# A graph layer and a routed feed-forward layer: other orders of work within a round of the graph stage, one round fewer of lag, and a norm moved ahead of relus

### What is the reference?

```python
def gnn(x):                       # x: layernorm of the input
    h = layer_norm(x, gamma, beta)
    agg = einsum('bij,bjh->bih', adj, h)
    return x + relu(agg @ W_rel + b_rel + h @ W_root)

def ffn(x):                       # x: layernorm of x1
    top, idx = top_k(x @ Wg.T + bg, 2)            # 8 experts
    p = softmax(top)
    return sum(p[e] * (relu(x @ W1[e].T + b1[e]) @ W2[e].T + b2[e]) for e in idx)

x1 = x + gnn(layernorm(x))
out = x1 + ffn(layernorm(x1))
```

### What does the change do?

The lags of `x1`, its statistics and the parts behind it (turn, gate, top, place, scatter) fall by one, so that the stage has one round fewer. TensorE's `rel_root` becomes two parts, with the root product one round later, and the turn of the normalized rows now ends the round of the group before. VectorE's parts are put in another order: the codes, buckets and places of older groups now stand at the head of a round, and parts that depend on each other stand apart. In the extra steps ScalarE's `norm` of the step after next now precedes the relus, and ahead of the first step the order of its four instructions changes.

```diff
-        A_LAG = 4
+        A_LAG = 3
 # GpSimd
-                if runs(t, c, 4, GROUPS):
-                    scatter(t, c - 4)
+                if runs(t, c, 3, GROUPS):
+                    scatter(t, c - 3)
 # ScalarE, graph stage
             def step(t, c):
-                if runs(t, c, 1, GROUPS):
-                    rel_out(t, c - 1)
                 if runs(t, c, 0, GROUPS):
...
                     hT_out(t, c)
-                if c == 0:
-                    skip_x(t, c)
                 if runs(t, c, -1, GROUPS):
                     norm_x(t, c + 1)
-                if runs(t, c, 2, GROUPS):
-                    x1T_out(t, c - 2)
-                if c >= 0 and runs(t, c, -1, GROUPS):
                     skip_x(t, c + 1)
-                x_too, y_too = runs(t, c, -2, GROUPS), runs(t, c, 2, GROUPS)
+                if runs(t, c, 1, GROUPS):
+                    x1T_out(t, c - 1)
+                if runs(t, c, 0, GROUPS):
+                    rel_out(t, c)
+                x_too, y_too = runs(t, c, -2, GROUPS), runs(t, c, 1, GROUPS)
                 if x_too or y_too:
                     roots(t, c, x_too, y_too)
 # ScalarE, passes
+                if extra(t, c) is not None and runs(t, c, -2, STEPS):
+                    norm(t, c + 2)
                 if runs(t, c, 0, STEPS):
                     relu_a(t, c)
-                if extra(t, c) is None and runs(t, c, -1, STEPS):
-                    xT_out(t, c + 1)
-                if runs(t, c, -2, STEPS):
-                    norm(t, c + 2)
-
-            for s in range(2):
-                norm(0, s)
+                if extra(t, c) is None:
+                    if runs(t, c, -1, STEPS):
+                        xT_out(t, c + 1)
+                    if runs(t, c, -2, STEPS):
+                        norm(t, c + 2)
+
+            norm(0, 0)
+            xT_out(0, 0)
             exps(0, 0)
-            xT_out(0, 0)
+            norm(0, 1)
 # VectorE, graph stage
-                x_too, y_too = runs(t, c, -1, GROUPS), runs(t, c, 3, GROUPS)
-                x_next, y_now = runs(t, c, -2, GROUPS), runs(t, c, 2, GROUPS)
-                first = c <= 1
-                if not first:
-                    now(x_stats, -2)
+                x_too, y_too = runs(t, c, -1, GROUPS), runs(t, c, 2, GROUPS)
+                x_next, y_now = runs(t, c, -2, GROUPS), runs(t, c, 1, GROUPS)
                 if x_too or y_too:
                     recip(t, c, x_too, y_too)
-                now(x1, 2)
+                now(codes, 3)
                 if x_too or y_too:
                     shifts(t, c, x_too, y_too)
-                if first:
-                    now(x_stats, -2)
-                if c == -1:
-                    split_bias()
-                if y_too:
-                    score_mul(t, c)
-                if isinstance(t, int) and c == 0:
+                now(buckets, 3)
+                now(x_stats, -2)
+                if c == 0:
...
+                now(place, 3)
+                if y_too:
+                    score_mul(t, c)
+                now(place_int, 3)
+                if y_too:
+                    score_add(t, c)
+                now(x1, 1)
+                now(x_aggr, -2)
+                now(y_stats, 1)
+                now(top, 2)
+                now(y_aggr, 1)
+                now(find, 2)
+                if y_too:
+                    meta_norm(t, c)
+                if x_next or y_now:
+                    vars_(t, c, x_next, y_now)
+                now(meta_gate, 2)
+                if c == -1:
+                    split_bias()
+                if c == 1:
+
                     dve.wait_ge(gate_mean_done, 1)
...
-                now(y_stats, 2)
-                if y_too:
-                    score_add(t, c)
-                    meta_norm(t, c)
-                now(x_aggr, -2)
-                now(top, 3)
-                now(y_aggr, 2)
-                now(find, 3)
-                now(place, 4)
-                if x_next or y_now:
-                    vars_(t, c, x_next, y_now)
-                now(meta_gate, 3)
-                now(place_int, 4)
-                now(codes, 3)
-                now(buckets, 3)
 # TensorE, graph stage
-            def rel_root(t, c):
+            def rel(t, c):
...
+            def root(t, c):
+                g, p = num(t, c), c % 2
                 at_least(pe, x1_ready, g - 1)
...
-                now(turn_n, 0)
+                now(rank_after, 4)
+                now(turn_x1, 2)
+                now(root, 1)
+                now(gate, 2)
                 now(conv, 1)
-                now(rank_after, 5)
-                now(rank, 4)
-                now(turn_x1, 2)
-                now(rel_root, 0)
+                now(rank, 3)
+                now(rel, 0)
...
-                now(gate, 2)
+                now(turn_n, -1)
```

More of the change, by code:

```diff
@@ L798, in vars_ @@
                 if y_too:
-                    dve.wait_ge(ymv_done, i - 1)
+                    dve.wait_ge(ymv_done, i)
                 at_least(dve, root_ready, i + 2)
@@ L837, in score_mul @@
                 i = num(t, c)
-                dve.wait_ge(gate_done, i - 2)
+                dve.wait_ge(gate_done, i - 1)
                 nc.vector.tensor_tensor(score_m[:, :, :], ps_gate[:, 0:GB * E].rearrange("p (b e) -> p b e", b=GB),
@@ L842, in score_add @@
             def score_add(t, c):
-                dve.wait_ge(scored, num(t, c) - 2)
+                dve.wait_ge(scored, num(t, c) - 1)
                 nc.vector.tensor_tensor(score[:, :, :], score_m[:, :, :], b_gate_s[:, :].unsqueeze(1).to_broadcast([P, GB, E]),
@@ L847, in meta_norm @@
             def meta_norm(t, c):
-                i, r = num(t, c), (c - 3) % RING
+                i, r = num(t, c), (c - 2) % RING
                 dve.wait_ge(scale_ready, i + 2)
```

### Where does the old version spend its time?

How to read it: one execution, slowest core, us unless ns; L and a number is a source line. 1 busy time by engine, 2 the same in 40 slices (tenths; PEclk the granted TensorE clock), 3 DMA queues, 4 the chain that set the end, 5 groups by cost and what they waited for, 6 DMA issues and landing times.

```text
span 757.7 us, 24887 instructions
## 1 busy us (share of the span) xinstructions
PE 715.5 (94%) x6299; PEld 689.9 (91%) x6299; DVE 627.5 (83%) x3837; ACT 440.9 (58%) x1477; POOL 451.2 (60%) x556
## 2 busy tenths in 40 slices
PE   5999999997389999999999999999999999999995
PEld 3999999997179999999999999999999999999994
DVE  4799999999958788888888888888888888876663
ACT  5999999994044444444544444444444444445884
POOL 4077777777655555555555555555566766754775
PEclk8999999999599999999999999999999999999998
DMA  5355555531421412123144433434652325361563
GB/s 150 99 152 152 162 150 151 152 109 57 138 68 54 130 53 84 53 86 110 37 134 129 157 102 98 144 100 130 210 171 72 97 66 159 114 216 43 95 126 30
DMA packets 46356, 86.02 MB, mean 114 GB/s; under 512 B 11024, under 2 KB 14864, under 8 KB 46272
## 3 DMA queue, kind: packets, MB, share of 16 engines
q1 hardware_dynamic: 29232, 55.47, 25.6%
q0 software_dynamic: 17040, 29.60, 14.1%
HBM read 183.28 MB, written 18.94 MB: 267 GB/s over the span
## 4 chain that ended last, share of the span: by engine, by line
PE 70%; DVE 18%; issue 4%; POOL 3%; ACT 2%; DMA 1%; POOLq 0%; SPq 0%; DVEq 0%; ACTq 0%
PE bank L1342 18%; PE bank L1319 18%; PE bank L1351 15%; PE bank L1327 15%; PE bank L1305 3%; DVE ystat L784 3%; POOL routed_rows L561 2%; DVE xstat L769 2%; DVE rows_s L833 2%; DVE which L863 2%; DVE top L856 1%; DVE hot L886 1%; DVE mv L791 1%; DVE mv L777 1%; ACT xl_s L661 1%
## 5 line engine op out<-in xcount | busy, mean ns | idle before, releaser
L726 ACT ACTIVATE h_a<-bank,w1a 128x128 f32<-128x128 f32 x512 | 146.5, 369 | 247.2 <-PE bank L1319 247.2
L594 POOL DMA_INDIRECT out_rows<-y_s,xin x128 | 126.1, 986 | 159.8 <-DVE y_s L1147 152.2
L1155 DVE TENSOR_SCALAR h_b<-bank,w1b 128x128 f32<-128x128 f32 x512 | 144.1, 344 | 26.6 <-PE bank L1327 25.8
L561 POOL DMA_INDIRECT routed_rows<-rows_s,place_i x128 | 124.7, 974 | 67.1 <-issue 42.1
L577 POOL DMA_INDIRECT xin<-routed_rows,place_in x128 | 124.4, 972 | 44.7 <-issue 44.7
L1342 PE MATMUL bank<-w2a,h_a 128*128 128x128 f32 x1024 | 135.8, 276 | 4.0 <-issue 3.8
L1319 PE MATMUL bank<-xT,w1a 128*128 128x128 f32 x1024 | 135.4, 275 | 1.1 <-ACT xT L736 1.1
L1351 PE MATMUL bank<-w2b,h_b 128*128 128x128 f32 x1024 | 135.3, 275 | 0.0
L1327 PE MATMUL bank<-xT,w1b 128*128 128x128 f32 x1024 | 135.3, 275 | 0.0
L1342 PEld LDWEIGHTS bank<-w2a,h_a 128*128 128x128 f32 x1024 | 124.6, 192 | 5.0 <-issue 4.6
L1319 PEld LDWEIGHTS bank<-xT,w1a 128*128 128x128 f32 x1024 | 124.6, 192 | 1.3 <-ACT xT L736 1.3
(11 more groups left out here) (161 smaller groups left out, 1283.2 us busy)
## 6 DMA issues: line engine op xcount, KB each, us to landing
w2a<-in_w SPq DMA_DIRECT2D x128, 320.0 KB
w2b<-in_w SPq DMA_DIRECT2D x128, 320.0 KB
w1a<-in_w SPq DMA_DIRECT2D x128, 258.0 KB
w1b<-in_w SPq DMA_DIRECT2D x128, 258.0 KB
x_in<-in_x SPq DMA_DIRECT2D x32, 256.0 KB
adj_in<-in_adj SPq DMA_DIRECT2D x32, 256.0 KB
w2x<-in_w SPq DMA_DIRECT2D x7, 320.0 KB, 3.8
routed_rows<-rows_s,place_i POOLq DMA_INDIRECT x128
```

The costliest lines, as they stand in the source:

```text
L561: pool.indirect_dma_start(out=routed, out_offset=bass.IndirectOffsetOnAxis(ap=place_i[:, r, b:b + 1], axis=0), in_=rows_s[:, r, b, :].bitc ...
L594: pool.indirect_dma_start(out=out, out_offset=bass.IndirectOffsetOnAxis(ap=xin[:, r, META_ID:META_ID + 1].bitcast(I32), axis=0), in_=y_s[: ...
L726: last = nc.scalar.activation(h_a[:, p, k * P:(k + 1) * P], ps_ha[p][:, k * P:(k + 1) * P], ACT.Relu, bias=b1[:, H + k:H + k + 1])
L1155: last = nc.vector.tensor_scalar(h_b[:, p, k * P:(k + 1) * P], ps_hb[p][:, k * P:(k + 1) * P], w1b_s[p][:, H + k:H + k + 1], 0.0, ALU.add, ...
```

### How fast was the old version?

| what | value |
|---|---|
| time of three runs, median | 757.98 us |
| the profiled execution's own time | 759.48 us |
| its span in the trace | 757.7 us |
| mean granted TensorE clock | 0.976 of full speed |
| busy over the span: PE, DVE, ACT, POOL | 94%, 83%, 58%, 60% |
| busy from 100 to 140 us, inside the graph stage: PE, DVE, ACT, POOL | 38.97, 39.69, 37.58, 28.91 of 40 us |
| busy from 700 to 740 us, inside the extra steps for the most part: PE, DVE, ACT, POOL | 40.00, 26.40, 33.78, 29.89 of 40 us |
| chain that ended last, share of the span | PE 70%, DVE 18%, issue 4%, POOL 3%, ACT 2% |

### What was expected?

It took the first place plus GpSimd's 128 scatters to bound the graph stage, and TensorE the last 27 steps. 758.0 - 8 (earlier scatters) - 1 (shorter rounds) - 2 (norm ahead of relus) = 747 us, 80% range 742 to 753.

### Faster or slower?

The edit saved 1.2% of the run time.

The changed kernel takes 749.16 us, median of 4 runs (747.02 to 750.47); the kernel before took 759.13 us in the same comparison (757.25 to 761.27, 4 runs). The ratio is 0.9879, 95% interval 0.9852 to 0.9907: faster by 1.2%, some 9.2 us (the two medians differ by 10.0 us). The spans of the two profiled executions are 757.7 and 748.7 us.

What follows compares the result with a forecast made beforehand.

Steps and rivals of the forecast that it cites:

- the graph stage was to bring 9 us: Graph stage: scatters starting near 30 us end about 8 us earlier, plus 1 us for slightly shorter rounds.
- the passes were to bring 2 us: Last 27 steps: the norm ahead of the relus takes away TensorE's wait for yn, counted as 2 us.
- The end of the stage as the first place plus the scatters' own time: Graph stage, GpSimd's queue: 128 scatters at 1.27 us follow the first place, so an earlier start ends them about 8 us earlier.
- two rows that do not show it: Graph stage: waits for places end near 178 us, scatters then run back to back to 203.99; only 4.7 us lost.
- Rounds 0.1 us shorter: Graph stage: separating dependent neighbours and ScalarE's 0.27 us wait for coef shorten a round some 0.1 us, counted as 1 us.
- 2 us from the extra steps: Last 27 steps: the early norm removes the turn's 0.17 us wait for yn but delays the relus; 2 us counted.
- 2.7 us of 4.7: Last 27 steps: removing the wait for yn gives at most 4.7 us; relus are delayed, so only 2 us counted.
- The opposite side: Graph stage: less slack makes engines wait for each other, rounds go from 5.3 to 5.7 us, 760 us; slower had chance 0.08.

### Why was the prediction right, and where its steps were not?

The time was right: 747 us was forecast, in a range of 742 to 753 us, and 749.16 us was measured. Both causes of the gain were named: about half of it comes from the graph stage, where VectorE hands over its places (the row numbers that GpSimd's scatters wait for) earlier by one round and more, and nearly half from the extra steps, where the norm now stands ahead of the relus. But one step of the argument was wrong, and the terms of the sum were mis-sized in opposite senses: the graph stage was to bring 9 us and brought 5.0, the passes were to bring 2 us and brought 4.3. That the sum came within 2 us is in part luck.

**The main cause.** With the graph stage's change alone the kernel took 753.45 us, 5.0 us less by its ratio (0.9934); with the passes' change alone 754.03 us, 4.3 us less (0.9943); both together 9.2 us less (0.9879). In the graph stage, one round less of lag and a place at the head of a round bring the places forward. The first place came 10.0 us earlier (36.8 to 26.8 us): 5.2 us because the first x1 (the graph layer's result) starts at 16.8 and not at 22.0 us, and 4.8 us because the way from x1 to place fell from 14.8 to 10.0 us. At the 26th of 32 groups 7.5 us are left, and at the last scatter 6.7 us (205.3 to 198.5 us). What the lag alone and the order alone would bring was not measured.

**The end of the stage as the first place plus the scatters' own time: this step failed.** It was argued that the scatters, at 1.27 us each, are a queue that ends earlier by as much as it starts earlier. With the first scatter held at 37.96 us, where it was before the change, and all else of the change kept, the last scatter started at 198.66 us, against 198.51 us without the hold, and the kernel took 751.16 us and not the 757 to 759 us that giving back 10 us would mean. Some 8 of the 10 us of an earlier start are thus only more waiting for places; that the last 1.9 us did not show at the end has another cause, a pause of 1.67 us in GpSimd's queue that only the kernels without the hold have. A group's four scatters take 5.07 us and its round 5.26 to 5.33 us, so through the full rounds GpSimd waits for VectorE, and the last place that it waits for sets the end. Before the change that was group 26's at 168.4 us: its first scatter started at 169.46 us and the last one 35.8 us later, 1.5 us more than 27 intervals of 1.27 us, since two scatters were stretched to 1.7 us. After the change it was group 29's at 176.75 us: its first scatter started at 177.81 us and the last one 20.7 us later, 1.7 us more than 15 intervals, for that pause and a scatter of 1.36 us. The 6.7 us are then 10.0 us at the first place, less 2.5 for longer rounds up to group 26, less 0.6 for three more groups at the pace of rounds and not of scatters, less 0.2 for the pause and the stretches.

The forecast read the end of the queue off two rows that do not show it: the scatter near 178 us has the usual 0.30 us ahead of it and waits for nothing, and the one at 203.99 us is the last but one, so that 6.0 us and not 4.7 were lost on the way. The last place, of group 32, came only 1.0 us earlier: from group 26 to group 32 the places took 22.7 us before and 29.2 us after. Before, GpSimd was behind in that stretch, and 6 us of faster places at the end were of no use to it; the change gave up just these.

**Rounds 0.1 us shorter: wrong in sign.** The forecast counted 1 us for dependent neighbours pulled apart. A round, from one of VectorE's reciprocals to the next, went in the median from 5.26 to 5.33 us, and from the first to the 26th place the mean went from 5.26 to 5.37 us (131.6 and 134.1 us over 25 rounds), which costs 2.5 us of the 10.0. VectorE was busy 99% of the time from 40 to 160 us before and after. One new wait is visible: the reciprocal that opens a round starts 0.03 us behind the end of ScalarE's roots, where it had 0.48 us before. But with one part of VectorE's work moved so that it had 0.56 us, the round grew to 5.44 us and the kernel took 751.41 us, no less than without the move; another instruction then stood right behind the aggregates it waits for. So taking away the wait for the roots does not bring back the 0.07 us, and which gaps make them up is open. The Trainium skill (Perfetto Trace Analysis, section "DVE / Act Engine Instruction") says that an instruction's reported end is the acknowledged write, and that its semaphore is seen after that. The trace agrees: most of VectorE's instructions start some 0.08 us before the end of the one ahead, and the reciprocal only 0.03 us behind the end of the roots it waits for.

**2 us from the extra steps: right in kind, too small.** The wait of TensorE's turn for the normalized rows was 0.17 us a step. It is gone, and the 26 steps from the first to the last add took 50.4 us after, against 53.7 us: 3.3 us. With the passes' change alone they took 50.3 us, 3.4 us less; the rest of its 4.3 us is inside the interval of that ratio (some 2.7 to 5.9 us). The forecast held back 2.7 us of 4.7 for relus that come later; what comes back in the products is only 0.13 us in every other step.

**The opposite side did not come.** It was feared that less slack would let the engines wait for each other and stretch the round to 5.7 us. It was 5.33 us, with VectorE still busy 99% of the time.

**What was not in the forecast.** The main steps started at half the granted clock: after 1.4 us without work ahead of the first turn, the clock fell to half for 3.4 us, which had not happened there before the change, although the idle time was 1.4 us there too; what else it takes is open. With six more of the matmuls that only warm TensorE, in that idle time, the clock stayed at full speed (1.00 against 0.66 from 206 to 211 us), and from the first gather to the first product of the fourth step it took 0.5 us less. The kernel then took 747.25 us; its interval overlaps with the changed kernel's, so more than those 0.5 us is not shown. With the graph stage's change alone, where the clock fell for 6.8 us, the stretch from the first gather to the fourth step took 17.5 us against 15.4 us before.

### What carries over to other kernels?

Where a producer's rounds and a consumer's queue take nearly the same time (here 5.3 and 5.07 us a group), ask which late item the consumer waits for, not when it starts: with the same rounds, most of an earlier start (here some 8 of 10 us) is only more idle time. Pulling a pipeline together by a round brings forward every item of the full rounds, but it can make the last rounds longer: here the places of the groups 27 to 30 came every 4.1 to 4.8 us before and every 5.1 to 5.3 us after, and from group 26 to the last VectorE's waits for TensorE's numbering of the rows rose from 0.5 us to 3.1 us in all. In an engine's order, a part that the neighbour engine waits for in every step goes ahead of longer work (here the norm ahead of the relus, 3.4 us over 26 steps), and it pays to check that what fills a gap isn't needed to fill another.

### What did the runs show of the hardware that was not expected?

- The granted clock of TensorE can fall to half shortly after work has begun again: in the changed kernel the first turn started at 205.98 us and the clock fell at 207.4 us. In the kernel with the graph stage alone changed, TensorE was without work for 2.6 us ahead of the first turn and for 1.4 us behind it, and the granted clock was 0.52 from 205 to 212 us; in the changed kernel, with 1.4 us ahead of the first turn, the half clock lasted 3.4 us; with six more warming matmuls, which cut the idle time ahead of it to 0.3 us, it did not fall at all. The kernel before did not show the fall with 1.4 us of idle time ahead of the turn and 1.1 us behind it, so the idle times alone do not decide it.
- A stream of 128 indirect scatters ran without a pause at 1.27 us from start to start, when its places were there ahead of it (127 intervals in 160.7 us). Not every queue is so even: in the changed kernel, and in the three others with its graph stage and no hold, GpSimd paused for 1.66 to 1.67 us at the same scatter, the 114th, and in all kernels without the hold single scatters near the end of the stage took 1.15 to 1.71 us in place of 0.96 us; the profile shows no cause.
